# A front-phase MLP: second-matrix turns reordered to u u y y with one wait, and residual additions shared between GpSimd and VectorE

**Profile.** The page is one execution under the profiler, slowest core; times in us unless marked ns, Lnnn a source line. Parts: engine busy times, 40 slices in busy tenths (PEclk is TensorE's granted clock), DMA queues, the critical chain, the costliest instruction groups (busy, mean ns, idle before and its releaser), DMA issues. The chain is left out here.

```text
span 813.3 us, 20210 instructions; the slowest of 8 cores (806.7 to 813.3 us)
## 1 busy us (share of the span) xinstructions
PE 695.3 (85%) x8414; PEld 391.2 (48%) x8414; DVE 553.3 (68%) x1031; ACT 396.0 (49%) x671; POOL 168.0 (21%) x140
## 2 busy tenths in 40 slices
PE   5998886958999999696584699899989779999997
PEld 3654442625665555253463344444444345555554
DVE  1466765796553974554477788788873658988886
ACT  2344335115777787677542145554446644333332
POOL 0000553891000342000434511121113210000000
PEclk9898999978999999799887799999999989999999
DMA  8540000000002540000508304030000000000000
GB/s 191 125 120 1 2 2 1 2 1 2 2 2 84 177 141 28 1 2 1 189 30 148 59 10 51 10 53 1 2 1 1 1 2 3 15 3 15 2 16 15
DMA packets 18682, 30.69 MB, mean 38 GB/s; under 512 B 6078, under 2 KB 7872, under 8 KB 18464
## 3 DMA queue, kind: packets, MB, share of 16 engines
q1 hardware_dynamic: 18016, 28.35, 14.7%
q10 hardware_dynamic: 576, 1.05, 0.3%
HBM read 25.78 MB, written 3.55 MB: 36 GB/s over the span
## 5 line engine op out<-in xcount | busy, mean ns | idle before, releaser
L1647 DVE TENSOR_REDUCE mx<-pair 114x1 f32<-114x456 f32 (+3 forms) x188 | 108.2, 607 | 26.0 <-PE pair L1489 13.5
L1628 ACT ACTIVATE prob<-pair 128x684 f32<-128x684 f32 (+5 forms) x144 | 82.0, 595 | 82.4 <-PE pair L1538 60.1
L667 ACT ACTIVATE gelu_out<-front_ps,b 128x514 f32<-128x514 f32 x128 | 85.0, 691 | 65.9 <-PE front_ps L529 39.8
L1768 PE MATMUL pair<-HN,ex_w 64*64 64x257 f32 x1408 | 99.9, 397 | 0.9 <-ACT sq L1854 0.5
L1854 ACT ACTIVATE sq<-pair 128x514 f32<-128x514 f32 x88 | 52.8, 600 | 94.5 <-PE pair L1768 94.5
L242 POOL TENSOR_TENSOR sq<-HC 128x514 f32<-128x514 f32 x42 | 50.7, 1228 | 218.8 <-ACT HC L342 167.2
L1486 PE MATMUL pair<-k_stack,q_stack 96*114 96x456 bf16 (+3 forms) x240 | 75.1, 348 | 12.9 <-DVE mx L1647 7.1
L529 PE MATMUL front_ps<-XN,w 64*64 64x257 f32 x1024 | 83.6, 404 | 0.5 <-DVE XN L330 0.5
L1885 DVE TENSOR_TENSOR ex_hu<-sq,pair 128x514 f32<-128x514 f32 x88 | 60.6, 688 | 14.6 <-PE pair L1768 9.6
L1768 PEld LDWEIGHTS pair<-HN,ex_w 64*64 64x64 f32 x1408 | 48.0, 136 | 43.0 <-DVE ex_hu L1885 29.2
L545 PE MATMUL front_ps<-gelu_out,w2c 64*64 64x257 f32 x896 | 66.5, 384 | 0.2
(11 more groups left out here) (228 smaller groups left out, 1264.7 us busy)
## 6 DMA issues: line engine op xcount, KB each, us to landing
gelu_out<-in_patches SPq DMA_DIRECT2D x16, 393.5 KB
silu_sel_hid<-sel_rows SPq DMA_DIRECT2D x32, 128.5 KB, 3.5
sel<-sel_rows SPq DMA_DIRECT2D x32, 128.5 KB, 3.5
q_stack<-parts_d SPq DMA_DIRECT2D x24, 128.5 KB, 4.6
parts_d<-part SPq DMA_DIRECT2D x12, 192.8 KB, 6.7
k_stack<-parts_d SPq DMA_DIRECT2D x24, 64.2 KB, 4.8
ex_w<-in_ex_w SPq DMA_DIRECT2D x2, 704.0 KB, 5.2
out<-ex_out ACTq DMA_DIRECT2D x4, 257.0 KB, 2.7
```

The costliest lines, as they stand in the source:

```text
L667: nc.scalar.activation(gelu_out[:, i % 2, m, q, :, :], S[(4 * i + k) % 2][:, :, 0:CH], ACT.Gelu_apprx_tanh, bias=b1[:, m:m + 1]).then_inc( ...
L1628: nc.scalar.activation(prob[(u // 2) % 3][0:m, 2 * kv:2 * kv + 2, 0:w], ps[n % 2][0:m, :, 0:w], ACT.Exp, scale=0.25).then_inc(expd, 1)
L1647: nc.vector.tensor_reduce(out, places[(NU * x + n) % len(places)][0:TB, 0:nh * w].rearrange("p (h n) -> p h n", h=nh), axis=AX.X, op=ALU.m ...
L1768: last = nc.tensor.matmul(out[64 * c:64 * c + 64, h, 0:CH], w[64 * h:64 * h + k, 128 * t + 64 * c:128 * t + 64 * c + 64], x[64 * h:64 * h ...
```

**Starting point.**

| | before |
|---|---|
| time, median of 3 runs | 817.24 us (816.67 to 832.34) |
| the profiled execution's own time | 815.05 us |
| span of the profiled execution, slowest core (core 3) | 813.3 us |
| spans of the 8 cores | 806.7 to 813.3 us |
| PE busy | 695.3 us (85%) |
| DVE busy | 553.3 us (68%) |
| ACT busy | 396.0 us (49%) |
| POOL busy | 168.0 us (21%) |

**Reference program.**

```python
weights = (einsum('bsd,do->bso', x, wr) + br)[..., 0]
k = max(1, int(0.5 * s));  kk = k - 1 if k > 1 else 1
_, idx = top_k(weights, k);  sel_idx = idx[:, :kk]
sel = take_along_axis(x, sel_idx[:, :, None], axis=1)
h = gelu(einsum('bkd,dh->bkh', sel, w1) + b1)      # 64 -> 256
y = einsum('bkh,hd->bkd', h, w2) + b2              # 256 -> 64
y = y * take_along_axis(weights, sel_idx, axis=1)[..., None]
processed = zeros_like(x).at[batch_idx, sel_idx].set(y)
return processed + x          # x is the normed input; the caller adds h as well
```

**Patch.** Two things. In the MLP loop the order of the turns of one image becomes u0 u1 y0 y1 u2 u3 y2 y3 instead of u0 u1 y0 u2 y1 y2 u3 y3, and the y turns take the pairs (half m, cross) in another order, (0, no) (1, no) (1, yes) (0, yes), so that only turn 2 waits for TensorE's own earlier turns. The additions of the normed input are split: GpSimd does images 0 to 19 as before, VectorE images 20 to 31 right after the bisection, ahead of its weighing loop; a second semaphore counts these, and ScalarE and VectorE wait for the one that belongs to the image.

```diff
--- before.py
+++ after.py
@@ -119,6 +119,7 @@
 PAIRS_AT = {4: 2, 7: 2, 9: 4, 12: 2, 15: 2, 18: 2, 21: 2}
 ROW_ROOT_AT = 9
 NSEL = 4
+NXP = 20
 BITS = 31
 NSTEP = BITS + 3
 TOP_END = 2 + 6 + 1 + 3 * BITS - 1 + 1 + 2 + 5 + 2 + 2
@@ -192,7 +193,7 @@
         g_ready, silu_done, y_ready, y_added = (P.sem(x) for x in ("g_ready", "silu_done", "gate_y_ready", "gate_y_added"))
         w_pairs, w_rooted = P.sem("w_pairs"), P.sem("w_rooted")
         u_ready, gelu_done, mlp_read = (P.sem(x) for x in ("u_ready", "gelu_done", "mlp_y_read"))
-        x_added, weighed, ended = P.sem("x_added"), P.sem("weighed"), P.sem("mlp_ended")
+        x_added, x_added_late, weighed, ended = P.sem("x_added"), P.sem("x_added_late"), P.sem("weighed"), P.sem("mlp_ended")
         top, counted, sel_out = P.sem("top_step"), P.sem("top_counted"), P.sem("sel_out")
         sel_in = [P.sem(f"sel_in{k}") for k in range(NSEL)]
         down = P.sem("mlp_turns")
@@ -220,6 +221,13 @@
 
 
 
+
+        def x_is_added(eng, i):
+
+            if i < NXP:
+                eng.wait_ge(x_added, i + 1)
+            else:
+                eng.wait_ge(x_added_late, i - NXP + 1)
 
         def square_source(eng, r, n):
             if own(r):
@@ -532,13 +540,13 @@
 
                 def narrow(x, turn):
 
-                    m, cross = turn // 2, turn in (1, 2)
+                    m, cross = (0, 1, 1, 0)[turn], turn // 2
                     if turn == 0 and x >= 1:
                         pe.wait_ge(mlp_read, x)
-                    if turn % 2:
-                        pe.wait_ge(down, 4 * x + turn)
-                    else:
-                        pe.wait_ge(gelu_done, 4 * x + turn + 2)
+                    if turn == 2:
+                        pe.wait_ge(down, 4 * x + 2)
+                    elif turn < 2:
+                        pe.wait_ge(gelu_done, 4 * x + 2 * turn + 2)
                     for z in range(2):
                         q = z ^ cross
                         for h in range(2):
@@ -548,7 +556,7 @@
 
                 step = 0
                 for i in range(B + 1):
-                    for at, (kind, k) in enumerate((("u", 0), ("u", 1), ("y", 0), ("u", 2), ("y", 1), ("y", 2), ("u", 3), ("y", 3))):
+                    for at, (kind, k) in enumerate((("u", 0), ("u", 1), ("y", 0), ("y", 1), ("u", 2), ("u", 3), ("y", 2), ("y", 3))):
                         if kind == "u" and i < B:
                             widen(i, k)
                         if kind == "y" and i >= 1:
@@ -675,7 +683,7 @@
                     if i >= 1:
                         x = i - 1
                         act.wait_ge(down, 4 * x + 4)
-                        act.wait_ge(x_added, x + 1)
+                        x_is_added(act, x)
                         nc.scalar.activation(XN[:, x, :, :], S[2][:, :, 0:CH], ACT.Identity,
                                              bias=(b2 if own(x) else b2c)[:, 0:1]).then_inc(mlp_read, 1)
                 act.preload_act_table_set("natural_log_exp_and_others")
@@ -714,7 +722,7 @@
                 for r in range(LATE[1]):
                     square_early(pool, r, 1)
 
-                for i in range(B):
+                for i in range(NXP):
                     pool.wait_ge(normed[1], i + 1)
                     pool.wait_ge(w_pairs, i // 2 + 1)
                     nc.gpsimd.tensor_tensor(stream(i), stream(i), XN[:, i, :, :], op=ALU.add).then_inc(x_added, 1)
@@ -842,10 +850,13 @@
                     dve.wait_ge(sel_in[i % NSEL], 32 * (i // NSEL) + 32)
                     nc.vector.tensor_tensor(XN[:, i, :, :], XN[:, i, :, :], sel[i % NSEL][:], ALU.mult).then_inc(weighed, 1)
 
+                for i in range(NXP, B):
+                    nc.vector.tensor_tensor(stream(i), stream(i), XN[:, i, :, :], ALU.add).then_inc(x_added_late, 1)
+
                 def end(i):
 
                     dve.wait_ge(weighed, i + 1)
-                    dve.wait_ge(x_added, i + 1)
+                    x_is_added(dve, i)
                     nc.vector.tensor_tensor(stream(i), stream(i), XN[:, i, :, :], ALU.add).then_inc(ended, 1)
 
                 for i in range(B + 1):
```

**After the run.** Change in run time: -2.7%.

| | before | after |
|---|---|---|
| time, median of the undisturbed runs | 816.67 us | 794.4 us (793.5 and 795.2) |
| ratio, 95% interval | | 0.9731 [0.9689, 0.9773] |
| the profiled execution's own time | 815.05 us | 793.5 us |
| span, slowest core | 813.3 us (core 3) | 791.7 us (core 7) |
| MLP, start of the bias addition to the last y copy, median of 8 cores | 153.1 us | 134.6 us |

The change is faster by 2.7%, about 22 us, where 802.5 us had been forecast. In some runs the cores of one die show a lower granted clock and a longer time (two of the change's four, 800.2 and 816.4 us, and all three of the kernel with bias and sign without a second SBUF tensor, 825.0 to 862.5 us); they are left out here, and of a profile with such a die only cores 0 to 3 are read.

A forecast was written before the change was run, and what follows sets the result against it. The prediction took the MLP to be paced by TensorE's in-order queue, which stands still once for VectorE. It summed 817.2 - 10.8 (stall) - 4 (turn order) + 0.5 (later wait) to about 802.5 us, range 797.5 to 807.5.

The forecast's parts named there:

- a stall that goes: MLP, TensorE's first counting product behind VectorE's locked-out small addition: the wait vanishes, about -10.8 us, all on the path.
- the new turns: MLP turn order: three turns between each u turn and its gelu, where u2 had two; counted as -4 us.
- a later wait: Centring at image 20: a faster MLP gets there before VectorE has ended those images; +0.5 us.
- 4 to 5 us at most: MLP turns over 31 images: upper bound from 0.12 us lost per image plus hundredths at TensorE's own-turn waits.
- the bisection's chain: MLP, on VectorE: already holds some counting products, so not all of the new order's gain comes; no separate size.
- ScalarE's squares: MLP from image 21 on: ScalarE gets extra squares, so not all of the new order's gain comes; no separate size.
- The moved additions: VectorE after the bisection: twelve additions, 8.3 us, fit into its 10.03 us wait for weights through DRAM; 0 us.
- The rival on the slower side: MLP: additions overrun VectorE's gap by 8.3 us, turns bunch ScalarE's work 0.4 us per image; about 835 us, chance 0.01.

**Why the prediction was wrong in its size.**

The forecast held a time within 2% for likeliest, 802.5 us; measured were about 794 us, 22 us less than before, faster by 2.7%. Its terms, 10.8 us for a stall that goes, 4 us for the new turns and 0.5 us given back at a later wait, make 14.3 us (from its 817.2 us that is 802.9 us, not 802.5). In the MLP 18.5 us went. That a stall goes and that the turns wait less was said rightly; the stall was sized too small, and one of the two waits that the new turns take away was not seen.

**The main cause of the outcome** is a stall of TensorE that is gone. In the MLP VectorE adds a bias over 257 columns (128x257, two SBUF tensors), while GpSimd adds the normed input to the stream, one image after another without a pause. That addition took 13.7 us on all eight cores and now takes 0.43 us; behind it stood TensorE's first counting product of the bisection, and behind that product the MLP's turns: TensorE's last matmul ahead of the gap ended at 175.9 us, and both the product and the next turn began at 186.7 us. With the shared additions alone the kernel took 0.9826 of the time before, and the MLP 140.1 instead of 153.1 us. That it is GpSimd's row of additions is shown by its dose: with 32, 26 and 20 additions on GpSimd the bias addition took 13.7, 6.3 and 0.43 us. That it is the second SBUF input is shown by writing the bias without one, in the kernel before: it took 0.48 us under the same additions, and the next VectorE instruction with two SBUF tensors, a single column wide, took 7.67 us in its place.

This rule stands in the Trainium skill, SBUF — State Buffer, section "Who interferes with whom": a VectorE instruction with two SBUF inputs contends with a GpSimd instruction that reads SBUF, and one with at most one SBUF input, outside VectorE's two-port modes, does not. The 7.67 us and the 0.48 us of the kernel with the rewritten bias agree with both halves of it. The Trainium skill, SBUF — State Buffer, section "Summary: rules for kernel authors", has the second to issue blocked until the first finishes; here the bias addition with 26 additions on GpSimd was blocked for 6.3 us, over the rest of one GpSimd addition of 1.23 us and four more, so the measured wait is the longer one.

**The stall was sized at 10.8 us and was worth 12.6 us.** The forecast took the idle time of 10.76 us in front of TensorE's first counting product. From the start of the bias addition to that product it is 11.4 us less (14.4 against 3.0, medians of the cores). The idle time counts only from the modelled end of the last matmul, and turns overlap: elsewhere turns of 0.61 us follow each other every 0.43 us. The weight loads' idle time in front of the same product, 11.60 us, was nearer. Another 1.2 us was not in the sum at all. While TensorE stood still the granted clock fell: on core 3 it was 0.93 over 176 to 180 us and 0.50, the lower of its two levels, 1.2 GHz, over 180 to 186.6 us. It was 0.50 still over 186.7 to 187.6 us, when the turns went on, and 1.00, that is 2.4 GHz, over 190.1 to 194 us. The first turns took 1.26 us each, later ones 0.67 us. After the change core 7 shows a granted clock of 1.00 over 176 to 190 us. From the first counting product to the first y copy it takes 3.9 instead of 5.2 us, and 4.0 us with the shared additions alone.

**The new turns were sized at 4 us and gave 5.8 us**, or 5.4 us net of a longer wait at image 20, where the forecast had 3.5 us net. A turn is eight matmuls of 64x257, u turns with the MLP's first matrix and y turns with its second. From the first to the last y copy the kernel with shared additions takes 132.8 us with the old turns and 127.4 us with the new ones. The forecast had 0.12 us an image lost between y0 and u2, where u2 waits for a gelu two turns back, plus some hundredths at TensorE's waits for its own turns, "4 to 5 us at most", and took part of it back for the bisection's chain and ScalarE's squares. The step that failed is the count of such waits: u1 waits for a gelu only two turns back as well, and the new order puts three turns there too. In the kernel before, 18 of the 47 gelu waits stand at u1, after the change two of seven. Over images 2 to 16 the step from u0 to u1 took 0.57 us before and 0.48 us after, and the step behind y0 0.58 and 0.48 us, medians of the cores; each is worth about 0.1 us an image. So the gain passed even the upper bound of the forecast: over the first 18 images, where the bisection runs for most of the way, the slowest core of before took 4.02 us an image and that of after 3.80 us. The bisection's chain, named as a reason for less, did not keep it from 0.22 us an image.

**The wait at the centring of image 20**, where TensorE needs images that VectorE has ended, was put at +0.5 us and is +0.4 us on the median core and +0.6 us on the slowest: the two y copies around it lie 8.83 and 9.03 us apart, before 8.45 us on either. **The moved additions** were put at 0 us, and are: 7.34 us in VectorE's gap, with 3.42 us of waiting for the weights left.

**What stays open.** The 18.5 us of the MLP (153.1 to 134.6 us), taken from 816.67 us, give 798.2 us, which is already faster by 2.3% and still inside the range that was forecast (797.5 to 807.5 us). The rest of the way to 794 us lies elsewhere: in the span of the slowest core 21.6 us go (813.3 to 791.7 us). Behind the MLP the median core takes 488.2 us before and 486.5 us after, the slowest core 488.1 and 485.3 us, and there the forecast had no difference. The change touches no instruction there, and cores of one kernel scatter by more (487.1 to 491.4 us before, 483.0 to 490.3 us with the shared additions alone), so this can't be credited to it; no run separated it. The stretch tends to be longer where the clock granted in it is lower: with the shared additions alone it took 483.6 us on the core with the highest clock there (0.94) and 490.3 us on the one with the lowest (0.92), with the new order and the old pairs 485.4 us (0.94) and 493.9 us (0.92). The medians, 0.928 before and 0.932 after, point the same way, but that the clock is the cause, and why it differed, is not shown.

**The rival on the slower side**, additions that run past VectorE's gap and turns that bunch ScalarE's work, about 835 us, did not come about: the additions took 7.34 us and 3.42 us of the gap were left.

**What to carry to other kernels.**

A tiny VectorE instruction that takes many times what its neighbours of the same shape take, and ends just when GpSimd does, may well be waiting for GpSimd: count its SBUF tensors, and either end GpSimd's row ahead of it or give it one SBUF tensor, but then look at the next instruction with two, for the stall only moves there. When such a stall on the path is taken away, sum it from the start of the blocking instruction to the first released one, not from the matmul idle time, and add the turns that ran at the lower clock behind it. Before a new order of turns is priced, count for every turn how many turns lie between it and what it waits for, in the old order and in the new; the forecast did so for u2 and missed u1. A wait of TensorE on its own turns was hidden here only while other turns lay between: change the order and the pairs of the turns together.

**What had not been expected of the hardware.**

A VectorE instruction with two SBUF tensors did not get through between GpSimd's additions: it was held for 13.7 us, over the rest of one and ten more of 1.23 us each, and for 7.67 us when it was one column wide (0.16 us later on). GpSimd meanwhile kept its pace, 16.04 us for 13 additions while that instruction waited.

A wait on an own turn right behind it is dear: in the last image of the kernel before it set the next y turn 0.75 us behind its predecessor instead of 0.43 us, and with two of them in each image the MLP, from the first to the last y copy, took 17.1 us longer than with one wait that has two other turns between (144.5 against 127.4 us).
